# One graph, attention and MLP layer on one core: bias copies, second-half loads, edge tiles and MLP steps in another order

### Which function is being tuned?

```python
feat = concatenate([xn[src], xn[dst]], axis=1)          # xn = layernorm(x)
e_hh = relu(feat[:256] @ W_hh + b_hh)                    # 256 edges
e_oo = relu(feat[256:1536] @ W_oo + b_oo)                # 1280 edges
e_ho = relu(feat[1536:] @ W_ho + b_ho)                   # the other edges
logit = concatenate([e_hh, e_oo, e_ho]) @ W_a + b_a
alpha = softmax of logit over the edges of one dst
z = segment_sum(alpha * xn[src], dst)
gnn = concatenate([relu([xn, z][:128] @ W_hn + b_hn), relu([xn, z][128:] @ W_on + b_on)])
q, k, v = split(xn @ w_qkv + b_qkv);  q, k = elu(q) + 1, elu(k) + 1
mix = (q @ (k.T @ v)) / (q @ k.sum) @ w_proj + b_proj    # 16 heads
x = x + gnn + mix
x = x + mlp(layernorm(x))                                # two layers, 8-bit inputs, ternary weights
```

### What was edited?

Four edits. (1) In the chunks from HHT0 to PR1, as the program numbers them, the seeds of key (c, -1) are issued ahead of the split of the next chunk's second half. (2) In the table chunks the load of the second half of chunk c + 2 is issued between the second and the third store instead of after the fourth. (3) The 68 edge tiles, and four small attention steps, are dealt to other places. (4) In the MLP the steps of VectorE come in another order, and on ScalarE `gelu(3)` stands ahead of `copy_q2T(2)`.

```diff
-TILES = {HHT0: (1, 1), T5: (1, 3), HHB0: (3, 1), T6: (1, 3), HHT1: (3, 1), T7: (0, 3), HHB1: (3, 1), K0: (0, 3),
-         V0: (2, 2), K1: (3, 4), V1: (2, 3), Q0: (3, 4), Q1: (2, 3), HN0: (1, 1), ON0: (0, 1), PR0: (2, 3),
-         PR1: (2, 2)}
+TILES = {HHT0: (2, 0), T5: (1, 3), HHB0: (3, 2), T6: (1, 1), HHT1: (4, 0), T7: (2, 4), HHB1: (2, 2), K0: (1, 1), V0: (1, 2), K1: (4, 3), V1: (0, 6), Q0: (3, 4), Q1: (0, 3), HN0: (1, 1), ON0: (1, 0), PR0: (1, 3), PR1: (2, 4)}
...
-ATTEND = {(HN0, 1, 0): [(0, 0), (0, 1)], (ON0, 0, 0): [(0, 2), (0, 3)], ...}
-DEN8 = {(Q1, 1, 0): 0, (ON0, 0, 1): 1}
-KV_AT = {(K1, 0, 0): 0, (Q0, 0, 0): 1}
+ATTEND = {(HN0, 0, 0): [(0, 0), (0, 1)], (ON0, 0, 0): [(0, 2), (0, 3)], ...}
+DEN8 = {(Q1, 0, 3): 0, (ON0, 0, 1): 1}
+KV_AT = {(K1, 0, 0): 0, (Q0, 0, 1): 1}
...
             if c in TABLES:
                 n = TABLES.index(c)
                 for m in range(MT):
+                    if m == 2:
+                        load_next(c + 2, 1)
                     store(m % 2, table_tiles[...], was_read(c, m))
...
-            if c < ON1:
+            if c < ON1 and c not in TABLES:
                 load_next(c + 2, 1)
...
+            if HHT0 <= c < ON1:
+                seed(c, -1)
             if c < ON1:
                 hi_half(c + 1, 1)
...
-            seed(c, -1)
+            if c < HHT0 or c == ON1:
+                seed(c, -1)
...
         copy_qT(3)
+        gelu(3)
         copy_q2T(2)
-        gelu(3)
         copy_q2T(3)
...
         quantise_in(1)
-        finish_rows(2)
         hidden(0)
         norm_hidden(0)
         round_in(1)
+        finish_rows(2)
         norm_in(2)
+        hidden(1)
+        quantise_in(2)
         quantise_hidden(0)
-        quantise_in(2)
-        hidden(1)
         norm_hidden(1)
         round_in(2)
+        mlp_out(0)
+        quantise_hidden(1)
         finish_rows(3)
-        quantise_hidden(1)
         norm_in(3)
-        mlp_out(0)
+        hidden(2)
         quantise_in(3)
-        hidden(2)
         norm_hidden(2)
         round_in(3)
         quantise_hidden(2)
-        mlp_out(1)
         hidden(3)
         norm_hidden(3)
+        mlp_out(1)
+        quantise_hidden(3)
         mlp_out(2)
-        quantise_hidden(3)
         mlp_out(3)
```

More of the change, by code:

```diff
@@ L94 @@
        [("z", a, j) for a in range(2) for j in range(4)]
-ATTEND = {(HN0, 1, 0): [(0, 0), (0, 1)], (ON0, 0, 0): [(0, 2), (0, 3)], (ON0, 1, 0): [(1, 0), (1, 1)], (ON0, 1, 2): [(1, 2), (1, 3)]}
-DEN8 = {(Q1, 1, 0): 0, (ON0, 0, 1): 1}
-KV_AT = {(K1, 0, 0): 0, (Q0, 0, 0): 1}
+ATTEND = {(HN0, 0, 0): [(0, 0), (0, 1)], (ON0, 0, 0): [(0, 2), (0, 3)], (ON0, 1, 0): [(1, 0), (1, 1)], (ON0, 1, 2): [(1, 2), (1, 3)]}
+DEN8 = {(Q1, 0, 3): 0, (ON0, 0, 1): 1}
+KV_AT = {(K1, 0, 0): 0, (Q0, 0, 1): 1}
 MAX_AT = (PR1, 1, 2)
```

### What did one profiled run look like?

The page is one execution under the profiler, slowest core; times in us unless marked ns, Lnnn a source line. Parts: engine busy times, 40 slices in busy tenths (PEclk is TensorE's granted clock), DMA queues, the critical chain, the costliest instruction groups (busy, mean ns, idle before and its releaser), DMA issues.

```text
span 687.4 us, 8270 instructions
## 1 busy us (share of the span) xinstructions
PE 613.1 (89%) x2772; PEld 463.3 (67%) x2774; DVE 519.0 (75%) x852; ACT 278.4 (40%) x440; POOL 214.0 (31%) x179
## 2 busy tenths in 40 slices
PE   3999999899896997999999996989999779998642
PEld 2888888688685886888888763558875217886321
DVE  7778934469794875979799797869767997567666
ACT  3234423343523425474654436534334665401202
POOL 3000124317473360637657552042000000232210
PEclk9999999999999898999999998999999999999785
DMA  8854375989999698679979995467782033986213
GB/s 325 334 185 130 134 273 186 355 314 340 416 383 403 215 373 319 234 280 385 411 250 399 350 319 179 175 226 268 235 290 95 7 118 118 315 267 171 42 35 119
DMA packets 44334, 171.43 MB, mean 249 GB/s; under 512 B 5508, under 2 KB 5892, under 8 KB 37124
## 3 DMA queue, kind: packets, MB, share of 16 engines
q1 hardware_dynamic: 19440, 86.19, 33.7%
q0 software_dynamic: 21744, 79.90, 33.0%
q10 hardware_dynamic: 3108, 4.81, 2.6%
HBM read 154.08 MB, written 16.80 MB: 249 GB/s over the span
## 4 chain that ended last, share of the span: by engine, by line
PE 60%; DVE 14%; DMA 10%; issue 9%; ACT 5%; DVEq 0%; SPq 0%; ACTq 0%
PE bank_low L1619 16%; PE bank_low L1621 16%; PE bank_low L1620 16%; DMA w_raw<-in_wt 5%; DMA edge_tables<-stage 3%; PE bank_low L1952 2%; DVE hot_src L1370 2%; PE bank_high L1619 2%; DVE w_lo L1007 2%; PE bank_high L1621 2%; PE bank_high L1620 2%; DVE gathered_rows L1186 1%; DVE hot_dst L1350 1%; DMA x_in<-in_x 1%; DVE gathered_rows L1192 1%
## 5 line engine op out<-in xcount | busy, mean ns | idle before, releaser
L1619 PE MATMUL bank_low<-w_hi,xT_hi 128*128 128x512 f32 x484 | 195.6, 404 | 19.2 <-ACT bank_low L740 16.7
L1620 PE MATMUL bank_low<-w_lo,xT_hi 128*128 128x512 f32 x484 | 192.0, 397 | 0.0
L1621 PE MATMUL bank_low<-w_hi,xT_lo 128*128 128x512 f32 x484 | 191.8, 396 | 0.0
L622 POOL DMA_INDIRECT gathered_rows<-edge_tables,src_row x68 | 98.3, 1446 | 190.4 <-DVE gathered_rows L1192 158.8
L1007 DVE TENSOR_TENSOR w_lo<-w_raw,w_hi 128x2048 fp32r<-128x2048 f32 x49 | 112.1, 2289 | 56.2 <-ACT w_hi L709 53.5
L709 ACT ACTIVATE w_hi<-w_raw 128x2048 fp32r<-128x2048 f32 x49 | 93.7, 1914 | 135.2 <-PE bank_low L1621 91.0
L1619 PEld LDWEIGHTS bank_low<-w_hi,xT_hi 128*128 128x128 f32 x484 | 93.3, 193 | 41.6 <-issue 16.8
L1621 PEld LDWEIGHTS bank_low<-w_hi,xT_lo 128*128 128x128 f32 x484 | 93.0, 192 | 20.2
L1620 PEld LDWEIGHTS bank_low<-w_lo,xT_hi 128*128 128x128 f32 x484 | 93.5, 193 | 19.1
L1192 DVE SCALAR_TENSOR_TENSOR gathered_rows<-gathered_rows,wa_bc 128x1024 f32<-128x1024 f32 x68 | 83.3, 1225 | 2.3
L1186 DVE TENSOR_TENSOR gathered_rows<-gathered_rows,gathered_dst 128x1024 f32<-128x1024 f32 x68 | 82.9, 1219 | 0.1
(11 more groups left out here) (299 smaller groups left out, 894.5 us busy)
## 6 DMA issues: line engine op xcount, KB each, us to landing
w_raw<-in_wt SPq DMA_DIRECT2D x54, 1024.0 KB
edge_tables<-stage SPq DMA_DIRECT2D x32, 256.0 KB
bias_bc<-in_bias_rows ACTq DMA_DIRECT2D x16, 256.0 KB
x_in<-in_x SPq DMA_DIRECT2D x4, 512.0 KB, 9.1
xn_scratch<-xn SPq DMA_DIRECT2D x4, 512.0 KB, 6.8
node_top<-stage SPq DMA_DIRECT2D x8, 256.0 KB
mix_out<-stage SPq DMA_DIRECT2D x8, 256.0 KB
xn_raw<-xn_scratch SPq DMA_DIRECT2D x4, 512.0 KB, 7.9
```

Source lines behind the costliest of these rows:

```text
L622: pool.indirect_dma_start(dest, None, table_d[0:nodes, :], bass.IndirectOffsetOnAxis(ap=index[:, t:t + 1].bitcast(U32), axis=0), compute_o ...
L1619: pe.matmul(dest, lh, rh, start=start and i == 0, stop=False, skip_group_check=True)
L1620: pe.matmul(dest, lh, rl, start=False, stop=False, skip_group_check=True)
L1621: last = pe.matmul(dest, ll, rh, start=False, stop=last_one, skip_group_check=True)
```

### How fast was the old version?

| | |
|---|---|
| median of 3 runs | 690.84 us (687.32 to 694.49) |
| profiled execution, its own time | 689.17 us |
| its span in the trace | 687.4 us |
| mean granted TensorE clock | 0.956 |
| TensorE busy | 613.1 us (89%) |
| VectorE busy | 519.0 us (75%) |
| ScalarE busy | 278.4 us (40%) |
| GpSimd busy | 214.0 us (31%) |
| DMA | 171.43 MB, mean 249 GB/s |

### What happened to the run time?

Faster: a run takes 4.2% less time than it did.

| | before | after |
|---|---|---|
| median | 690.47 us (4 runs) | 662.23 us (659.67 to 662.79, 4 runs) |
| ratio | | 0.9581, 95% interval 0.9524 to 0.9637 |
| profiled span | 687.4 us | 661.0 us |
| mean granted TensorE clock | 0.956 | 0.974 |
| TensorE busy | 613.1 us (89%) | 607.9 us (92%) |

A forecast was written before the change was run, and what follows sets the result against it. TensorE was taken to bound the kernel until about 640 us; 14 (bias-copy waits) + 3 (clock) - 6 (waits for split weights) + 4 (end) = 15 us off 690.8 us gave about 676 us, 8 times in 10 between 664 and 687 us.

The forecast's parts named there:

- Seeding ahead of the second split removes the waits; the load gives zero.: Edge-table stages: bias copies ahead of the split save 14 of TensorE's 16.7 us of waits; the earlier second-half load, zero.
- Ahead of the MLP 14 + 3 - 6 = 11 us.: Before the MLP: 14 us fewer bias-copy waits, 3 us from clock, less 6 us of new waits for split weights.
- the 6 us taken back for the DMA: DMA share 1.02 from 160 to 200 us: TensorE running ahead would wait for split weights, costing 6 us.
- The other two terms, 14 and 3 us: Edge-table stages: 14 us of TensorE's bias-copy waits gone, and 3 us from granted clock recovered without the idling.
- The new deal is zero.: Edge tiles dealt to other places: their count stays the same, so the gain was put at zero.
- The end brings 4 us.: MLP end: two outputs leave VectorE's last chain (1.40 and 1.41 us); with the hidden layer ahead of input quantising, 4 us.
- The rival, 698 us: Table stages: the waiting load delays stores, 2 to 3 us in each of five; weight waits eat the rest; over 1% slower: 0.07.

### Why was the prediction wrong?

The direction was right and the size was not: 662.23 us were measured where 676 us (664 to 687 us) were forecast, a gain of 28.2 us and not 15 us. The main cause of the outcome is the earlier load of the second weight halves, which the prediction had priced at zero: alone it takes the kernel from 691.3 to 675.7 us. The new order of the MLP steps is the second, 10.8 us alone (692.2 to 681.3 us), and the new deal of the edge tiles the third, 3.5 us alone (691.3 to 687.9 us). The three add up to 30.0 us, and the kernel that has just these three took 660.5 us, 31.7 us less than the kernel before beside it. The place of the bias copies, which the forecast rested on, adds nothing measurable to them. By the traces 11.4 us of the gain were missing from the forecast: 4.6 us ahead of the MLP and 6.8 us in it.

- **"Seeding ahead of the second split removes the waits; the load gives zero."** TensorE did wait 18.1 us for bias copies. For 12.9 us of them, all ahead of 280 us, ScalarE had the copies behind a split that waited up to 9.6 us for its weights, as the prediction says; the other 5.1 us followed a stand of 8.53 us of ScalarE for VectorE's `qT` sums, with no late load in it. And the prediction took one cure, passing the wait, for the only one. What made the weights late was that SyncE issued the load behind four stores, each of which waited for an evacuation; issued after the second, it lands in time and the copies are not late either. The bias copies moved alone bring 10.9 us; put back in the otherwise changed kernel, they cost nothing (660.5 us against 662.2 us). The effects remove the same wait and do not add. With the bias copies alone moved, ScalarE stood 12.9 us for VectorE's `kbuf` sums and TensorE 8.03 us for the bias copies behind them, which no term of the forecast had; that 10.9 us come close to the 11 us forecast ahead of the MLP is luck. The changed kernel with only the load put back was not run; that the load is worth more than the bias copies rests on the two measured alone.
- **"Ahead of the MLP 14 + 3 - 6 = 11 us."** The traces show 15.6 us. The step that failed is the 6 us taken back for the DMA, whose share of 1.02 was read as a limit. In the changed kernel TensorE is busy for 40.00 of 40.00 us from 160 to 200 us at that same 1.02 and 405 GB/s. Its waits for split weights are 3.8 us in the whole run, and the longest of them, 2.5 us, stands at 406 us behind VectorE's `qT` sums, in a stretch with a DMA share of 0.52; 1.3 us are left where 6 us were taken back. The other two terms, 14 and 3 us, came out near their sizes, though by the load and the deal and not by the bias copies: of the 17.7 us lead at the first product of `oT_hi`, 13.0 us are idle time of TensorE (23.5 us before, 10.5 us after, from 120 us to that product), and the other 4.7 us go with the granted clock, which between 160 and 280 us rose from 0.96, 0.91 and 0.91 to 1.00, 1.00 and 0.96.
- **The Trainium skill on this reading.** "Perfetto Trace Analysis", under identifying the most-contended engine, warns that occupancy is misleading for DMA because there are 16 engines. Here the trace agrees that the share does not decide: 1.02 stands beside a TensorE busy for 37.37 of 40 us before and for 40.00 us after. The rate does not decide either, 403 GB/s before and 405 GB/s after. In that stretch of the kernel before, TensorE's 2.6 us of waiting were all for a bias copy and none for split weights.
- **"The new deal is zero."** Small alone, but it removes what the earlier load runs into. With the load alone, ScalarE stood 12.6 us for VectorE, which did five edge tiles of about 2.7 us ahead of the `kbuf` sums; with the new deal it does two and the wait is 3.4 us, and the first product of `oT_hi` starts 5.6 us sooner.
- **"The end brings 4 us."** This was forecast from the outputs taken out of VectorE's last chain. That part measured 3.1 us, behind the last `top` part, the step with which VectorE finishes the last row block for the MLP. Missed was the part ahead of it, 7.7 us: TensorE stood 5.1 us for the rounded second row block, since VectorE had put the finishing of the third block, which waits for TensorE's own next product, ahead of the rounding; and then it ran the next 16 matmuls in 9.40 us instead of 7.09 us. With that one step moved alone the kernel took 685.1 us, not 692.2 us.
- **The rival, 698 us, that held stores cost 2 to 3 us in each table stage.** It did not come: ScalarE waits 23.1 us for the stores of the tables, 24.5 us before.

### What carries over to other kernels?

When an engine waits for a transfer, look in the issuing queue for what stands ahead of it: a load behind stores that wait for results can be late without any lack of bandwidth (here the DMA share was 0.86 in the stage of the 9.04 us wait). Two cures of one wait can be worth one of them, so leave each out in turn before crediting either; here only the bias copies were left out. In an in-order engine's list of steps, put the step that another engine waits for ahead of the step that waits for that engine; here such a loop cost TensorE 5.1 us of wait and 2.3 us more in the slower matmuls behind it.

### What did the runs show of the hardware?

- After the 5.08 us pause at the end, TensorE's group of eight 128x128 transposes took 1.03 us and not 0.62 us, the next group 1.04 us and not 0.62 us, and the 16 matmuls behind them 9.40 us and not 7.09 us. The mean granted clock from 629 to 660 us was 0.83, with the pause in it; in the changed kernel from 613 to 637 us, over about the same products, it was 1.00. The mean lies between the two levels, 1.2 and 2.4 GHz. The Trainium skill, "TensorE: Matmul & The Clock Gate", Part 1, says that the slow clock is the default state and activity releases it; the rows agree, the pause came first and the slow groups behind it.
- The same shows in single matmuls: the first behind waits of 5.30, 6.29 and 8.03 us took 0.76 to 0.80 us, where the usual one takes 0.39 us.

```profile
278.63 0.80 PE L1621 MATMUL bank_low<-w_hi,xT_hi 128*128 128x512 f32 x1 [6.29 <-ACT bank_low L742]
```

- A DMA share of 1.02 to 1.03 with 408 to 414 GB/s held for 80 us on end without one wait of TensorE (the changed kernel with its bias copies put back, 160 to 240 us).
